# Routed experts: the weighting of the eight expert outputs on ScalarE, their sum on VectorE, the choice of the next group between the sums

**Profile.** The page is one execution under the profiler, slowest core; times in us unless marked ns, Lnnn a source line. Parts: engine busy times, 40 slices in busy tenths (PEclk is TensorE's granted clock), DMA queues, the critical chain, the costliest instruction groups (busy, mean ns, idle before and its releaser), DMA issues. The chain is left out here.

```text
span 11856.8 us, 120798 instructions
## 1 busy us (share of the span) xinstructions
PE 9249.2 (78%) x33592; PEld 5194.7 (44%) x33592; DVE 8708.1 (73%) x9321; ACT 5113.4 (43%) x9143; POOL 6375.7 (54%) x4000
## 2 busy tenths in 40 slices
PE   6777767777677777677776998988989796777777
PEld 2333333333333333333334998656565553433434
DVE  7999969999789998799994111363727282977878
ACT  4555435555355554455551000655556461321312
POOL 6999939999489997599991001000001000532523
PEclk8999989999889999899998998988989897566676
DMA  3333313333133332233431000000000004000000
GB/s 105 96 111 110 95 65 110 99 121 97 48 124 98 111 110 69 91 110 98 122 96 41 0 0 27 0 14 0 6 9 6 9 0 136 1 13 14 0 14 6
DMA packets 249170, 705.88 MB, mean 60 GB/s; under 512 B 28518, under 2 KB 37038, under 8 KB 244407
## 3 DMA queue, kind: packets, MB, share of 16 engines
q1 hardware_dynamic: 248730, 700.99, 19.0%
HBM read 665.43 MB, written 35.45 MB: 59 GB/s over the span
## 5 line engine op out<-in xcount | busy, mean ns | idle before, releaser
L834 POOL TENSOR_TENSOR sc_g<-sc_h,sc_cs 128x784 f32<-128x784 f32 x2048 | 3753.6, 1853 | 241.7 <-DVE sc_h L790 210.9
L613 PE MATMUL sc_ps_y<-sc_g,ident 128*128 128x392 f32 x8192 | 3291.7, 540 | 111.9 <-DVE y L763 96.3
L790 DVE TENSOR_TENSOR_SCAN sc_h<-sc_a,sc_state,sc_slot 128x784 f32<-128x784 f32 x1152 | 2127.6, 1847 | 49.6 <-ACT sc_a L685 8.8
L613 PEld LDWEIGHTS sc_ps_y<-sc_g,ident 128*128 128x128 f32 x8192 | 1581.6, 207 | 1328.0 <-issue 426.7
L827 POOL TENSOR_TENSOR sc_dbu<-sc_du,sc_bs 128x784 f32<-128x784 f32 x896 | 1666.8, 1860 | 92.7 <-DVE sc_du L753 92.7
L790 DVE TENSOR_TENSOR_SCAN sc_h<-sc_slot,sc_state,sc_dbu 128x784 f32<-128x784 f32 x896 | 1641.4, 1832 | 32.9 <-POOL sc_dbu L827 27.6
L604 PE MATMUL sc_slot<-sc_stk,w_sel 96*128 96x512 bf16 (+1 forms) x2304 | 611.7, 349 | 1256.3 <-DVE sc_h L790 1256.2
L685 ACT ACTIVATE sc_slot<-sc_delta,w_A 128x784 f32<-128x784 f32 x896 | 822.0, 917 | 1222.4 <-DVE sc_h L790 1220.1
L771 DVE TENSOR_TENSOR sc_slot<-sc_du,sc_slot 128x784 f32<-128x784 f32 x1152 | 1107.0, 961 | 124.5 <-PE sc_slot L604 124.3
L685 ACT ACTIVATE sc_a<-sc_delta,w_A 128x784 f32<-128x784 f32 x1152 | 1074.3, 936 | 6.1 <-DVE sc_h L790 3.0
L604 PEld LDWEIGHTS sc_slot<-sc_stk,w_sel 96*128 96x128 bf16 x2304 | 145.6, 98 | 1956.4 <-DVE sc_h L790 1822.7
(11 more groups left out here) (313 smaller groups left out, 13655.1 us busy)
## 6 DMA issues: line engine op xcount, KB each, us to landing
sc_cs<-scan_rows SPq DMA_DIRECT2D x1024, 392.0 KB, 3.8
sc_bs<-scan_rows SPq DMA_DIRECT2D x448, 392.0 KB, 4.8
ex_up<-in_w SPq DMA_DIRECT2D x16, 1024.0 KB, 9.6
ex_down<-in_w SPq DMA_DIRECT2D x16, 1024.0 KB, 7.7
xb<-in_x SPq DMA_DIRECT2D x8, 1568.0 KB, 6.6
scan_rows<-sc_xs SPq DMA_DIRECT2D x64, 98.0 KB, 1.8
x_after_layer<-so_res SPq DMA_DIRECT2D x28, 224.0 KB, 1.9
xr<-x_after_layer SPq DMA_DIRECT2D x1, 6272.0 KB, 23.3
```

The costliest lines, as they stand in the source:

```text
L613: m = pe.matmul(ps_y[:, j, 0:HCH], w["ident"][:, :], g[:, i % GR, j * HCH:(j + 1) * HCH], start=(n == 0), stop=(n == NST - 1))
L790: dve.tensor_tensor_scan(h[:, i % HR, order], decays[:, order], inputs[:, order], state[:, k, s:s + 1], ALU.mult, ALU.add).then_inc(h_read ...
L834: pool.tensor_tensor(g[:, i % GR, :], h[:, i % HR, :], cs[:, n, :], ALU.mult).then_inc(g_ready, 1)
```

**Old kernel.**

- time, median of 3 runs (lowest to highest): 11872.74 us (11859.97 to 11885.27)
- profiled execution, its time / its span: 11858.38 us / 11856.8 us
- whole span, busy: PE / VectorE / ScalarE / GpSimd: 78% / 73% / 43% / 54%
- the stage for the fourth image, 11731.00 to 11856.80 us, busy: PE / VectorE / ScalarE: 98.51 / 105.82 / 5.03 us of 125.80

**Task.**

```python
def _L3_ffn_ref(x, router_w, router_b, expert_w, expert_b):
    B, N, D, C, E, K = (8, 8192, 128, 128, 8, 2)
    router_probs = jax.nn.softmax(x @ router_w + router_b, axis=-1)
    top_p, top_i = jax.lax.top_k(router_probs, K)
    top_p = top_p / jnp.sum(top_p, axis=-1, keepdims=True)
    expert_out = jnp.einsum('bnd,edc->bnec', x, expert_w) + expert_b
    gathered = jnp.take_along_axis(expert_out, top_i[..., None], axis=2)
    return jnp.einsum('bnk,bnkc->bnc', top_p, gathered)
...
t = t + _L3_ffn_ref(_ln_t(t), L3_ffn_router_w, L3_ffn_router_b, L3_ffn_expert_w, L3_ffn_expert_b)
```

**Change tried.** The product of the outputs and the gates is made by ScalarE, as eight copies of 112 x 128 with the gate as the scale, instead of by one operation of VectorE. VectorE keeps the sum over the experts. The choice of group g+1 (`choose`, `weights`) stands between the sums of group g; the turn of the gates stands after the second block of a group, and the join of a group and its addition to the residual stand in the next group. `mix` has two buffers of a group each.

```diff
--- before.py
+++ after.py
@@ -1548,7 +1548,7 @@
         inv = sb("inv", [BT, 2, PER])
         gate_t = sb("gate_t", [EX3, 2, SUB])
         prod = sb("prod", [BT, 2, EX3, P])
-        mix = sb("mix", [BT, 4, P])
+        mix = sb("mix", [BT, 2, PER, P])
         ps_l = ps("ps_l", [P, 512])
         ps_g = ps("ps_g", [P, 512])
         ps_e = ps("ps_e", [P, 2, 2, 512])
@@ -1568,47 +1568,79 @@
                                       w["router"][:, :], start=True, stop=True)
                     m.then_inc(routed, 1)
 
-                route(0)
-                for g in range(NSUB):
-                    for k in range(PER):
-                        n = g * PER + k
-                        wait(pe, scaled, n - 1)
-                        for q in range(2):
-                            m = pe.matmul(ps_e[0:BT, n % 2, q, :], xn[:, n * BT:(n + 1) * BT], w["experts"][:, q * 512:(q + 1) * 512],
-                                          start=True, stop=True)
-                        m.then_inc(applied, 1)
-                    if g + 1 < NSUB:
-                        route(g + 1)
+                def apply(n):
+                    wait(pe, scaled, n - 1)
+                    for q in range(2):
+                        m = pe.matmul(ps_e[0:BT, n % 2, q, :], xn[:, n * BT:(n + 1) * BT], w["experts"][:, q * 512:(q + 1) * 512],
+                                      start=True, stop=True)
+                    m.then_inc(applied, 1)
+
+                def turn(g):
                     wait(pe, step, (g + 1) * STEPS)
                     wait(pe, kept, g)
                     for k in range(PER):
                         m = pe.transpose(ps_g[0:EX3, k * BT:(k + 1) * BT], gate[:, g % 2, k, :], w["ident"][0:BT, 0:BT])
                     m.then_inc(turned, 1)
+
+                def join(g):
                     wait(pe, kept, g + 1)
                     wait(pe, added, g - 1)
                     for k in range(PER):
                         wait(pe, summed, g * PER + k + 1)
                         o = ps_o[:, g % 2, k * BT:(k + 1) * BT]
                         pe.matmul(o, w["expertb"][:, :], gate_t[:, g % 2, k * BT:(k + 1) * BT], start=True, stop=False)
-                        m = pe.matmul(o, mix[:, k, :], w["ident"][0:BT, 0:BT], start=False, stop=True)
+                        m = pe.matmul(o, mix[:, g % 2, k, :], w["ident"][0:BT, 0:BT], start=False, stop=True)
                     m.then_inc(joined, 1)
+
+                route(0)
+                for g in range(NSUB):
+                    apply(g * PER)
+                    if g + 1 < NSUB:
+                        route(g + 1)
+                    apply(g * PER + 1)
+                    turn(g)
+                    if g:
+                        join(g - 1)
+                    apply(g * PER + 2)
+                    apply(g * PER + 3)
+                join(NSUB - 1)
 
             @block.scalar
             def _(act):
-                for g in range(NSUB):
+                def grow(g):
                     act.wait_ge(step, g * STEPS + 7)
                     wait(act, step, (g - 1) * STEPS)
                     act.activation(less[:, g % 2, :, :], less[:, g % 2, :, :], ACT.Exp).then_inc(grown, 1)
+
+                def keep(g):
                     act.wait_ge(turned, g + 1)
                     wait(act, joined, g - 1)
                     act.copy(gate_t[:, g % 2, :], ps_g[0:EX3, 0:SUB]).then_inc(kept, 1)
 
+                def weigh(n):
+                    g, k = divmod(n, PER)
+                    act.wait_ge(step, (g + 1) * STEPS)
+                    act.wait_ge(applied, n + 1)
+                    wait(act, summed, n - 1)
+                    for e in range(EX3):
+                        q, r = divmod(e, PER)
+                        m = act.activation(prod[:, n % 2, e, :], ps_e[0:BT, n % 2, q, r * P:(r + 1) * P], ACT.Copy,
+                                           scale=gate[:, g % 2, k, e:e + 1])
+                    m.then_inc(scaled, 1)
+
+                grow(0)
+                for g in range(NSUB):
+                    weigh(g * PER)
+                    weigh(g * PER + 1)
+                    keep(g)
+                    if g + 1 < NSUB:
+                        grow(g + 1)
+                    weigh(g * PER + 2)
+                    weigh(g * PER + 3)
+
             @block.vector
             def _(dve):
-                dve.memset(logit[:, :, :, :], -FAR).then_inc(ready0, 1)
-                dve.memset(first_two[:, :, :, :], -FAR).then_inc(ready0, 1)
-                dve.wait_ge(ready0, 2)
-                for g in range(NSUB):
+                def choose(g):
                     s, base = g % 2, g * STEPS
                     dve.wait_ge(routed, g + 1)
                     dve.tensor_tensor(logit[:, s, :, 0:EX3], ps_l[0:BT, 0:PER * EX3].rearrange("p (k e) -> p k e", k=PER),
@@ -1630,9 +1662,13 @@
                     dve.wait_ge(step, base + 6)
                     dve.tensor_tensor(less[:, s, :, :], logit[:, s, :, 0:EX3], total[:, s, :].unsqueeze(2).broadcast_to([BT, PER, EX3]),
                                       ALU.subtract).then_inc(step, 1)
+
+                def weights(g):
+                    s, base = g % 2, g * STEPS
                     dve.wait_ge(step, base + 7)
                     dve.wait_ge(grown, g + 1)
                     wait(dve, turned, g - 1)
+                    wait(dve, scaled, (g - 1) * PER)
                     dve.tensor_tensor(gate[:, s, :, :], less[:, s, :, :], mask[:, s, :, :], ALU.mult).then_inc(step, 1)
                     dve.wait_ge(step, base + 8)
                     dve.tensor_reduce(total[:, s, :], gate[:, s, :, :], AX_X, ALU.add).then_inc(step, 1)
@@ -1641,19 +1677,35 @@
                     dve.wait_ge(step, base + 10)
                     dve.tensor_tensor(gate[:, s, :, :], gate[:, s, :, :], inv[:, s, :].unsqueeze(2).broadcast_to([BT, PER, EX3]),
                                       ALU.mult).then_inc(step, 1)
-                    dve.wait_ge(step, base + 11)
-                    for k in range(PER):
-                        n = g * PER + k
-                        dve.wait_ge(applied, n + 1)
-                        wait(dve, summed, n - 1)
-                        dve.tensor_tensor(prod[:, n % 2, :, :], ps_e[0:BT, n % 2, :, :].rearrange("p q (e c) -> p (q e) c", c=P),
-                                          gate[:, s, k, :].unsqueeze(2).broadcast_to([BT, EX3, P]), ALU.mult).then_inc(scaled, 1)
-                        dve.wait_ge(scaled, n + 1)
-                        wait(dve, joined, g)
-                        dve.tensor_reduce(mix[:, k, :], prod[:, n % 2, :, :].rearrange("p e c -> p c e"), AX_X, ALU.add).then_inc(summed, 1)
+
+                def gather(n):
+                    g, k = divmod(n, PER)
+                    dve.wait_ge(scaled, n + 1)
+                    wait(dve, joined, g - 1)
+                    dve.tensor_reduce(mix[:, g % 2, k, :], prod[:, n % 2, :, :].rearrange("p e c -> p c e"), AX_X, ALU.add).then_inc(summed, 1)
+
+                def add(g):
                     dve.wait_ge(joined, g + 1)
                     c = slice(g * SUB, (g + 1) * SUB)
-                    dve.tensor_tensor(t[:, c], t[:, c], ps_o[:, s, 0:SUB], ALU.add).then_inc(added, 1)
+                    dve.tensor_tensor(t[:, c], t[:, c], ps_o[:, g % 2, 0:SUB], ALU.add).then_inc(added, 1)
+
+                dve.memset(logit[:, :, :, :], -FAR).then_inc(ready0, 1)
+                dve.memset(first_two[:, :, :, :], -FAR).then_inc(ready0, 1)
+                dve.wait_ge(ready0, 2)
+                choose(0)
+                weights(0)
+                for g in range(NSUB):
+                    if g:
+                        add(g - 1)
+                    gather(g * PER)
+                    if g + 1 < NSUB:
+                        choose(g + 1)
+                    gather(g * PER + 1)
+                    gather(g * PER + 2)
+                    if g + 1 < NSUB:
+                        weights(g + 1)
+                    gather(g * PER + 3)
+                add(NSUB - 1)
 
             @block.sync
             def _(sync):
```

**Forecast.** VectorE was taken to bound the stage before, a ring of waits after: 14.6 plus 1.7 us a group, six such and 14.6 us of ends making 112.4 us an image against 123.9, 46 us saved: 11827 us, range 11775 to 11885.

**After the run.** The edit hardly moved the run time (-0.34%).

| | before | after |
|---|---|---|
| time, median of 7 runs (lowest to highest), us | 11861.15 (11856.97 to 11885.27) | 11822.37 (11817.36 to 11839.31) |
| ratio after/before, 95% interval | | 0.9966 (0.9954 to 0.9977) |
| profiled execution, time / span, us | 11858.38 / 11856.8 | 11839.31 / 11837.7 |
| VectorE / ScalarE busy over the span, us | 8708.1 / 5113.4 | 8568.1 / 5344.7 |
| stage for the four images, us | 125.95, 125.79, 126.17, 125.21 | 115.37, 111.84, 114.91, 114.90 |

The kernel is faster by 0.34%, about 40 us (27 to 55 by the interval). The last line of the table is read from the timelines, from the stage's first memset to the end of its last addition to the residual; it falls from 503.1 to 457.0 us, by 46.1 us. Read so, the fourth image's stage before runs from 11727.61 to 11852.82 us; the window given for it with the profile before begins 3.4 and ends 4.0 us later.

The account below looks back on a forecast made before the run.

Parts of the forecast that it names:

- VectorE bounds the stage: Inner group of 17.7 us: VectorE busy 15.36 us, otherwise waiting for the join; four products moved away take about 4.9 us.
- the 11.3 that the prediction left to VectorE: VectorE's own need in an inner group after the change, about 11.3 us, once the four products are gone.
- The new order makes a ring: Once a group, waits run through TensorE, VectorE and ScalarE back to the third weighting: about 14.6 us at 2.4 GHz.
- Eight copies on ScalarE: One block's weighting on ScalarE, taken as 0.14 to 0.21 us a copy, about 1.5 us for eight.
- TensorE idles for 3 us a group: TensorE waits some 3 us for the third weighting, then runs experts at 1.2 GHz: 1.7 us more, 16.3 us a group.
- The sum: Six rounds of 16.3 us plus 14.6 us make 112.4 us an image against 123.9; 46 us saved over four images.
- the ends: The part of an image's stage outside its six rounds of waits, taken as 14.6 us.
- The way to a slower kernel: TensorE's clock low for a whole round of waits, ScalarE's copies 0.3 us without overlap: 20 us a round, about 11917 us.

**Why the prediction came out as it did.**

The main cause of the gain, about 40 us of 11861: VectorE did the products, the sums, the choice and the addition of a group one after another, 15.4 us of work and 2.3 us of wait in 17.7; the change gave 4.9 us of that to an idle ScalarE and, with the choice and the join beside the weightings, cut the mean inner group (from one addition to the residual to the next) to 16.5 us. Both halves are needed for it: with the product left on VectorE the new order alone took 37 us more than the kernel before, and with the old order ScalarE's weighting alone saved 14 us. What holds the group at 14.9 us or more is no longer an engine's work (VectorE is busy for 10.4 us of it) but a ring of waits through three engines. That is shown by the kernel in which only the choice of the next group and its exponential were moved behind the second sum and the fourth weighting: with the same work and TensorE's clock at full speed throughout, a group took 12.91 us where it had taken 14.92, and the kernel 11760.3 us.

- *VectorE bounds the stage, and the product is worth 4.9 us a group to it.* Right: its busy time in a group fell from 15.36 to 10.45 us. Two readings beside it were off and don't enter the sum. Of the 2.3 us in which it did no work, only 1.55 us were its wait for the join; 0.35 us were a wait for the exponential, the rest short gaps. And 15.36 less 4.9 is 10.5 us, not the 11.3 that the prediction left to VectorE.
- *The new order makes a ring (third weighting, experts, router, experts, turn, join, addition, one sum, choice, exponential, and again the third weighting), 14.6 us with TensorE at 2.4 GHz.* The mechanism was right; the sum had a slip and one term too small. The terms as listed make 14.2 us, not 14.6. Eight copies on ScalarE took 2.18 us, not 1.5: they follow each other after 0.25 us (seven in 1.7 us), not after 0.14 to 0.21. The estimate was taken from copies without a scale from a tile, which last 0.25 to 0.30 us; these have one and last 0.40. With 0.7 us more on 14.2 the ring is the 14.9 us that was measured.
- The Trainium skill, page "ScalarE: Activation LUTs", section "What ACT_TABLE_LOAD costs", states 186 ns and 0.833 ns an element for an activation, some 93 ns more for each scale or bias read through a pointer, and an overlap of some 93 ns between neighbours. An estimate from it is 0.39 us for one of these copies and 0.29 us from one to the next; the trace agrees with the length (0.40) and shows the neighbours closer (0.25).
- *TensorE idles for 3 us a group, then runs at 1.2 GHz as it did before, which costs 1.7 us in each group.* This is the step that failed: it took one wait and one level of the clock for every group, after a single place of the kernel before. The wait was 3.4 us in only 10 of the 20 inner groups of the trace; in the other 10 the low level had already stretched the third and fourth experts of the group (5.0 to 5.3 us, not 3.6), so that the wait was 1.7 to 2.0 us, and the experts behind it ran at the high level, 2.4 GHz (1.97 us for four instructions). Behind the 3.4 us the level was low for all or part of them in 9 of 10, which cost 1.4 to 4.5 us: in the longest groups through both experts, the router and the turn, 9.31 us for work of 4.86, so 4.4 us and not 1.7. The eleven groups without this cost took 14.5 to 14.9 us. Over the high-level group of 14.9 us (14.5 for the last inner group of an image, whose chain has no router step) the nine sum to 33 us, 1.65 us for each of the twenty groups. The mean so came out near 1.7 by chance, not by the mechanism as it was put. With needless matmuls in that wait no inner group took over 16.0 us, and the stage of the four images fell from 457.0 to 438.3 us in the traces; the median of the runs, 11807.7 against 11822.4, is too close to tell them apart by itself.
- The Trainium skill, page "TensorE: Matmul & The Clock Gate", section "What's actually happening", says that the clock is gated to one of two rates by how busy the engine has been of late, and that how much work runs at the low rate can change from run to run. The trace agrees with the two rates: the same work behind the same 3.4 us of wait ran at either level, in a group with a granted clock of 1.00 and in one with 0.73. That was within one run; how the share changes from run to run, no run here shows.
- *The sum.* Forecast were 112.4 us an image where 123.9 stood, 46 us over four; the stage measured 114.3 and 125.8, so 46.1 us. Both forecasts are 1.9 us an image too low, which cancels in the difference: before, it is mainly the longer first group and the addition at the end, which the sum left out; in the change the five inner groups, 16.5 us and not 16.3, hold 0.8 us of it, and the ends the rest. The runs differ by 39 us in the median; why some 6 us of the stage's gain don't show there was not settled, and the interval, 27 to 55 us, holds both. The code that didn't change varies by as much: from one such stage to the next the trace before took 332.2 to 334.7 us and the one after 332.2 to 339.2. That the forecast of 11827 us lies so near 11822 is in part luck: the 46 us were taken from a median of three runs, 11872.7 us, and over seven runs the kernel before took 11861.2, so a gain 7 us too large was taken from a start 12 us too high.
- *The way to a slower kernel, the low level for a whole ring and copies of 0.3 us without overlap.* It came in part and in a few groups: in five of the twenty inner groups the experts, the router and most of the turn ran at the low level, and these took 19.3 to 19.4 us, near the 20 that this way was given. But the join behind them ran at the high level, the copies overlap, and the next group was a short one.

**What to carry to other kernels.**

When work moves from a full engine to an idle one, follow the waits once round through all engines before summing what each engine has to do: here no engine was busy for more than 13.2 us in a group of 14.9 us, because the choice stood between a sum and the weighting that frees TensorE's buffer. Ask of each step in the ring whether the next step needs it or merely stands behind it in an engine's order; moving two steps that no one yet needed was worth more (62 us, with what the clock gave back) than the whole change (40 us). And test the halves of a change apart: here one was a loss by itself, the other a third of the gain.

**What the runs showed of the hardware that was not expected.**

- In the changed kernel the level of TensorE's clock went with the length of its wait, but the wait alone doesn't settle it. The first experts behind 3.4 us of wait ran at the low level in nine of ten inner groups, up to 3.76 us for four instructions, and in the tenth at the high level, 1.97 us; behind 1.7 to 2.0 us they ran at the high level in ten of ten. Yet in the kernel before, a wait of 1.86 us was followed by a pair of matmuls of the join that took 0.76 us, where such a pair takes 0.47 at the high level. With the wait filled but for 0.39 us the level still fell later in some groups. What decides it stays open.
- The low level can eat the wait that comes next. In the ring the third and fourth experts and the wait behind them made 7.0 us either way, 3.60 and 3.40 or 5.29 and 1.69. A group whose first experts ran low had slow third and fourth experts too in all seven cases with another inner group behind it, and so a short wait; this is how the two kinds alternate in the fourth image, 14.90, 19.36, 14.91, 19.30 us.
- A ScalarE copy of 112 x 128 with a scale from a tile lasts 0.40 us, but eight in a row take 2.18 us, so neighbours overlap by about 0.15 us (0.40 less 0.25).
